# A recurrent block on one core: fewer and larger dt matmuls, transposes in four banks, W_out split inside the first step, another order at both ends

**Profile.** One profiled execution on the slowest core, in us unless ns is written; L12 is line 12 of the kernel. 1 busy time (PEld: TensorE's weight loads), 2 busy tenths in 40 slices (PEclk: granted clock), 3 DMA queues, 4 the chain that ended last, 5 costly groups with the idle time before them and its releaser, 6 DMA issues.

```text
span 2368.5 us, 51242 instructions
## 1 busy us (share of the span) xinstructions
PE 2303.3 (97%) x16720; PEld 1982.5 (84%) x16720; DVE 1832.0 (77%) x3361; ACT 1439.4 (61%) x3239; POOL 1144.1 (48%) x932
## 2 busy tenths in 40 slices
PE   6999999999959999999999999999999999999998
PEld 5777777777748888889888888888888888888897
DVE  6877878787857787777777778778777777777876
ACT  4555555656556665666666666666566666666663
POOL 3434343333303555555555555555555555555555
PEclk9999999999989999999999999999999999999999
DMA  6332323232333334443334444333444433344431
GB/s 207 114 109 97 126 92 130 92 130 92 113 129 109 117 126 154 150 145 125 117 117 139 156 138 150 117 117 117 155 156 136 134 117 117 129 160 141 152 117 54
DMA packets 158636, 301.48 MB, mean 127 GB/s; under 512 B 26512, under 2 KB 65424, under 8 KB 158096
## 3 DMA queue, kind: packets, MB, share of 16 engines
q1 hardware_dynamic: 158608, 301.13, 37.9%
HBM read 230.80 MB, written 70.29 MB: 127 GB/s over the span
## 4 chain that ended last, share of the span: by engine, by line
PE 66%; DMA 2%; ACT 1%; DVE 1%; issue 0%; POOL 0%; SPq 0%; POOLq 0%; ACTq 0%; DVEq 0%
PE s_proj L1628 26%; PE s_out L1628 15%; PE s_state_ps L1696 4%; PE s_state_ps L1628 4%; PE s_g_ps L1628 4%; PE s_pair L1711 3%; PE s_pair L1684 3%; PE s_out L1711 2%; PE s_pair L1726 2%; DMA ahead_w_in_raw<-cum_rows 2%; PE s_out L1726 2%; ACT ahead_w_in_raw L1306 1%; PE s_g_ps L1670 1%; PE s_pair L1736 0%; DMA s_gz<-in_L_attn_W_out 0%
## 5 line engine op out<-in xcount | busy, mean ns | idle before, releaser
L1628 PE MATMUL s_proj<-ahead_x_split,ahead_front 128*128 128x260 f32 (+1 forms) x5376 | 717.4, 288 | 26.4 <-DVE ahead_w_in_raw L1436 20.8
L1628 PEld LDWEIGHTS s_proj<-ahead_x_split,ahead_front 128*128 128x128 f32 x5376 | 672.5, 190 | 47.9 <-DVE ahead_w_in_raw L1436 21.3
L1436 DVE SCALAR_TENSOR_TENSOR ahead_w_in_raw<-s_proj,ahead_taps,ahead_w_in_raw 128x256 f32<-128x256 f32 x960 | 456.3, 481 | 175.7 <-ACT ahead_w_in_raw L1282 156.3
L1179 POOL TENSOR_TENSOR s_ct_grown<-s_ct_grown,s_ct 128x1024 f32<-128x1024 f32 x128 | 305.2, 2395 | 140.3 <-DMA s_ct_grown<-grow_rows 119.1
L1306 ACT ACTIVATE ahead_w_in_raw<-ahead_w_in_raw,s_cum 128x128 f32<-128x128 f32 x1024 | 325.2, 389 | 55.7 <-DMA ahead_w_in_raw<-cum_rows 55.3
L1282 ACT ACTIVATE ahead_w_in_raw<-s_proj,ahead_tap_bias,ahead_taps 128x256 f32<-128x256 f32 x320 | 179.8, 562 | 280.2 <-DVE s_xs L1447 146.8
L1628 PE MATMUL s_out<-s_wo_hi,s_y_hi 128*128 128x512 f32 x512 | 203.7, 398 | 1.4 <-DVE s_y_lo L1502 1.4
L1628 PE MATMUL s_out<-s_wo_hi,s_y_lo 128*128 128x512 f32 x512 | 203.1, 397 | 0.0
L1628 PE MATMUL s_out<-s_wo_lo,s_y_hi 128*128 128x512 f32 x512 | 202.4, 395 | 0.0
L1205 POOL TENSOR_TENSOR s_gz<-s_xs,s_gz 128x512 f32<-128x512 f32 x128 | 165.2, 1302 | 64.5 <-DVE s_xs L1496 64.5
L786 PE MATMUL f_ps_k<-ahead_front 128*128 128x512 f32 x768 | 182.9, 394 | 6.1 <-DVE ahead_front L606 6.1
(11 more groups left out here) (185 smaller groups left out, 4604.1 us busy)
## 6 DMA issues: line engine op xcount, KB each, us to landing
ahead_w_in_raw<-cum_rows SPq DMA_DIRECT2D x128, 512.0 KB, 5.3
s_ct_grown<-grow_rows SPq DMA_DIRECT2D x128, 512.0 KB, 5.9
ahead_x_raw<-xh_cols SPq DMA_DIRECT2D x32, 520.0 KB, 4.2
ahead_x_raw<-xl_cols SPq DMA_DIRECT2D x32, 520.0 KB, 5.2
xh_cols<-ahead_front SPq DMA_DIRECT2D x16, 1024.0 KB, 4.5
xl_cols<-ahead_x_split SPq DMA_DIRECT2D x16, 1024.0 KB, 7.0
s_gate<-gate_rows SPq DMA_DIRECT2D x32, 512.0 KB, 7.3
s_residual<-in_L_attn_u SPq DMA_DIRECT2D x32, 512.0 KB, 8.4
```

The lines of the kernel that those rows point to most:

```text
L1179: nc.gpsimd.tensor_tensor(v, v, ct[:, c * P:(c + 1) * P].unsqueeze(1).to_broadcast([P, HALF, P]), ALU.mult)\
L1436: nc.vector.scalar_tensor_tensor(acc[:, q % 2, :], proj_ps[q % 2][:, t + 1:t + 1 + T], taps[:, j, t:t + 1], acc[:, q % 2, :], ALU.mult, AL ...
L1628: last = nc.tensor.matmul(out, a(k), b(k), start=(k == 0 and j == 0), stop=(k == blocks - 1 and j == 2))
```

**Starting point.**

| | us |
|---|---|
| median of 3 runs | 2370.4 |
| the profiled execution, its own time | 2370.25 |
| span of its trace | 2368.5 |
| TensorE (PE) busy | 2303.3 (97%) |
| TensorE weight loads (PEld), overlapping | 1982.5 (84%) |
| VectorE (DVE) busy | 1832.0 (77%) |
| ScalarE (ACT) busy | 1439.4 (61%) |
| GpSimd (POOL) busy | 1144.1 (48%) |

**Task.**

```python
xn = layernorm(u)
# branch s: a selective state-space model, D_INNER=1024, D_STATE=128, 16 heads of 64
zxbcdt = xn @ W_in                                   # z | xBC | dt
dt = softplus(zxbcdt[..., -16:] + dt_bias)
xBC = silu(causal_conv4(xBC, conv_w) + conv_b)       # x | B | C
A = -exp(A_log)
y = ssd(x * dt[..., None], A * dt, B, C, chunk)      # decays are exp of running sums of A*dt
y = (y + x * D) * silu(z)
s = (y * rsqrt(mean(y * y) + eps) * norm_w) @ W_out
# branch g: a feed-forward gate
xr, xk = mu * xn + (1 - mu) * xn_of_the_previous_token
g = silu(sigmoid(xr @ W_r.T) * (square(relu(xk @ W_k.T)) @ W_v.T))
out = u + s * g
```

**Patch.** In the FFN phase the high and low parts of dt are transposed (four transposes into 128 columns of a bank) and added by VectorE, where before four matmuls with a 0/1 matrix did both. The running sums of all four chunks of 128 tokens are one matmul with 64 rows instead of four with 16 rows each, and turning them is one transpose instead of four. The transposes of the next input go to four banks, two of them those of the k product, instead of two in turn. In the first tile the weight transposes and the dt projection stand elsewhere.

In the SSM phase W_out is loaded into the x, residual and gate tiles instead of xs and gz, and its split goes from before step 0 into two places late in step 0; decays 0 to 3 of step 0 go into the step too, and step 0 loads the next x later. In the last step the states that nothing reads are left out, and the order of the last operations differs.

```diff
@@ FFN phase, tiles @@
-        cum_row = kr[0:N_HEAD, KD - 1, :]
-        grow_row = kr[0:N_HEAD, KD - 2, :]
+        cum_row = kr[0:C * N_HEAD, KD - 1, 0:P]
+        grow_row = kr[0:C * N_HEAD, KD - 1, P:2 * P]
+        AT_CUM = 2 * C * N_HEAD
+        AT_LAST = AT_CUM + C * N_HEAD
@@ FFN phase, SyncE: stores of the dt rows @@
         def row_tile(to, n):
-            return to[bass.ds(n * C, C), :, :].rearrange("c h l -> h c l")
+            return to[bass.ds(n * C, C), :, :].rearrange("c h l -> (c h) l")
...
             def store_rows(n):
...
-                sp_.dma_start(row_tile(cum_rows, n), cum_row.rearrange("h (c l) -> h c l", l=P)).then_inc(rows_stored, 16)
+                sp_.dma_start(row_tile(cum_rows, n), cum_row).then_inc(rows_stored, 16)
@@ FFN phase, ScalarE @@
-                    nc.scalar.activation(xt[:, k, 1:T + 1], (ps_x[k] if first_tile else ps_t[k % 2])[:, :], ACT.Copy)\
-                        .then_inc(xt_done, 1)
+                    nc.scalar.activation(xt[:, k, 1:T + 1], ps_x[k][:, :], ACT.Copy).then_inc(xt_done, 1)
...
             def dt_exp(n, first_tile):
-                act.wait_ge(dtt_done, n + 1)
+                act.wait_ge(dt_added, n + 1)
...
-                nc.scalar.activation(sp[:, 0, :], ps_t[1][:, 0:C * N_HEAD], ACT.Abs).then_inc(sp_act, 1)
-                nc.scalar.activation(sp[:, 5, :], ps_t[1][:, 0:C * N_HEAD], ACT.Copy).then_inc(sp_act, 1)
-                act.wait_ge(sp_act, 3 * n + 1)
+                nc.scalar.activation(sp[:, 0, :], sp[:, 5, :], ACT.Abs).then_inc(sp_act, 1)
+                act.wait_ge(sp_act, 2 * n + 1)
...
             def cum_rows_out(n):
...
-                nc.scalar.activation(cum_row, ps_t[0][0:N_HEAD, :], ACT.Copy).then_inc(cumrows_done, 1)
+                nc.scalar.activation(cum_row, ps_t[0][0:C * N_HEAD, 0:P], ACT.Copy).then_inc(cumrows_done, 1)
...
-                        if not first_tile and m == KD - 2:
+                        if not first_tile and m == KD - 1:
...
-                        if not first_tile and m == KD - 1:
...
-                    if c == 1:
+                    if c == 0:
@@ FFN phase, VectorE @@
+            def add_parts(n, first_tile):
+                dve.wait_ge(dtt_done, n + 1)
+                if not first_tile:
+                    dve.wait_ge(dt_set, n)
+                v = ps_t[1][:, 0:AT_CUM].rearrange("p (c two h) -> p two c h", two=2, h=N_HEAD)
+                raw = sp[:, 5, :].rearrange("p (c h) -> p c h", h=N_HEAD)
+                nc.vector.tensor_copy(raw, v[:, 0, :, :]).then_inc(dt_copied, 1)
+                dve.wait_ge(dt_copied, n + 1)
+                nc.vector.tensor_tensor(raw, v[:, 1, :, :], raw, ALU.add).then_inc(dt_added, 1)
@@ FFN phase, VectorE, body: between squares and softplus @@
+                add_parts(n, first_tile)
@@ FFN phase, TensorE, turn @@
-                        pe.wait_ge(sp_act, 3 * n - 1)
-                    pe.wait_ge(xt_done, n * KD + k - 1)
+                        pe.wait_ge(dt_added, n)
+                    if k == 2:
+                        pe.wait_ge(kr_done, n * KD)
...
-                        last = nc.tensor.transpose(ps_t[k % 2][:, c * P:(c + 1) * P], xn[:, c, k * P:(k + 1) * P],
+                        last = nc.tensor.transpose(ps_x[k][:, c * P:(c + 1) * P], xn[:, c, k * P:(k + 1) * P],
@@ FFN phase, TensorE @@
             def dt_columns(n, first_tile):
-                if first_tile:
-                    pe.wait_ge(consts_set, 7 + n_batch)
-                else:
+                if not first_tile:
...
-                    last = nc.tensor.matmul(ps_t[1][:, c * N_HEAD:(c + 1) * N_HEAD], dt_raw[:, c * P:(c + 1) * P],
-                                            both[:, :], start=True, stop=True)
+                    last = nc.tensor.transpose(ps_t[1][:, 2 * c * N_HEAD:2 * (c + 1) * N_HEAD],
+                                               dt_raw[:, c * P:(c + 1) * P], ident[0:2 * N_HEAD, 0:2 * N_HEAD])
...
             def sums(n, last_tile):
...
-                    pe.wait_ge(xt_done, (n + 1) * KD + 3)
-                for c in range(C):
-                    last = nc.tensor.matmul(ps_t[0][0:N_HEAD, c * P:(c + 1) * P], decay_in[:, c // 2, c % 2, :], tri[:, :],
-                                            start=True, stop=True)
-                last.then_inc(cumr_done, 1)
+                    pe.wait_ge(xt_done, (n + 1) * KD + 1)
+                nc.tensor.matmul(ps_t[0][0:C * N_HEAD, 0:P], decay_in[:, :, :, :].rearrange("p r c h -> p (r c h)"),
+                                 tri[:, :], start=True, stop=True).then_inc(cumr_done, 1)
...
             def turn_sums(n, last_tile):
...
-                    pe.wait_ge(xt_done, (n + 2) * KD)
+                    pe.wait_ge(xt_done, (n + 1) * KD + 2)
...
-                for c in range(C):
-                    at = C * N_HEAD + c * N_HEAD
-                    last = nc.tensor.transpose(ps_t[1][:, at:at + N_HEAD], cum_row[:, c * P:(c + 1) * P],
-                                               ident[0:N_HEAD, 0:N_HEAD])
-                last.then_inc(cumt_done, 1)
+                nc.tensor.transpose(ps_t[1][:, AT_CUM:AT_LAST], cum_row, ident[0:C * N_HEAD, 0:C * N_HEAD])\
+                    .then_inc(cumt_done, 1)
@@ FFN phase, TensorE, body @@
-                    if m == (3 if first_tile else 2):
+                    if not first_tile and m == 2:
...
+                    if first_tile and m == 0:
+                        for k in range(KD):
+                            turn_weight("r", k)
...
-                    if first_tile and m < 2:
+                    if first_tile and m == 2:
...
-                            turn_weight("rv"[m], k)
+                            turn_weight("v", k)
...
+                    project_dt(n, first_tile)
@@ SSM phase, W_out staging @@
-        wo_raw = [xs[:, :, :].rearrange("p c d -> p (c d)").rearrange("p (j d) -> p j d", d=DM), gz[:, :, :]]
+        wo_raw = [ahead.x_raw[:, 0:4 * DM].rearrange("p (j d) -> p j d", d=DM), residual[:, :, :], gate[:, :, :]]
+        WO_AT = [(0, 0), (0, 1), (0, 2), (0, 3), (1, 0), (1, 1), (2, 0), (2, 1)]
+
+        def wo_block(j):
+            return wo_raw[WO_AT[j][0]][:, WO_AT[j][1], :]
@@ SSM phase, SyncE, load_rest of step 0 @@
+                    sp_.wait_ge(S["wo_lo_set"], XT)
@@ SSM phase, SyncE, before the steps @@
+            sp_.wait_ge(S["dec_stored"], 16 * N_FFN)
+            load_columns(0, True)
...
-            sp_.wait_ge(S["dec_stored"], 16 * N_FFN)
-            load_columns(0, True)
+            load_cum(0, 1, True)
...
-            for i in range(2):
-                sp_.dma_start(wo_raw[i], wov[:, i * QT:(i + 1) * QT, :]).then_inc(S["wo_loaded"], 16)
...
-            for i in range(1, 4):
+            for i, at in enumerate((0, 4, 6)):
+                sp_.dma_start(wo_raw[i], wov[:, at:at + (4, 2, 2)[i], :]).then_inc(S["wo_loaded"], 16)
+            for i in range(2, 4):
@@ SSM phase, SyncE, body: load_x of step 0 goes behind load_grow(n, 3) @@
+                if not first_tile and not last_tile:
...
+                if not last_tile:
...
+                if first_tile:
+                    sp_.wait_ge(S["wo_lo_set"], 4)
+                    load_x(n + 1)
@@ SSM phase, GpSimd, body and after the steps @@
-                decay_state(n, 1, first_tile)
-                decay_state(n, 2, first_tile)
+                if not last_tile:
+                    decay_state(n, 1, first_tile)
+                decay_state(n, 2, first_tile, last_tile)
...
-                decay_state(n, 3, first_tile)
+                if not last_tile:
+                    decay_state(n, 3, first_tile)
...
+            gate_y(N - 1, 3)
...
-            gate_y(N - 1, 3)
@@ SSM phase, ScalarE, conv_tanh and z_tanh @@
-                elif q == 0 and first_tile:
-                    act.wait_ge(S["wo_lo_set"], XT)
...
             def z_tanh(n, u, first_tile):
...
-                if first_tile:
-                    act.wait_ge(S["wo_lo_set"], XT)
-                else:
+                if not first_tile:
@@ SSM phase, ScalarE @@
+            def split_high(j):
+                if j == 0:
+                    act.wait_ge(S["g_stored"], 16 * (N_FFN + 3))
+                    act.wait_ge(S["rows_stored"], 16 * N_FFN)
+                    act.wait_ge(S["grow_stored"], 16 * N_FFN)
+                    act.wait_ge(S["wo_loaded"], 48)
+                nc.scalar.activation(wo_hi[:, j, :], wo_block(j), ACT.Copy,
+                                     scale=norm_cols[:, j:j + 1]).then_inc(S["wo_hi_set"], 1)
+
+            def first_step(decays, parts=()):
+                for u in decays:
+                    decay(0, u)
+                for j in parts:
+                    split_high(j)
@@ SSM phase, ScalarE, body: decays 0 to 5 of step 0 behind conv_tanh 1, 2, 3, conv_in 5, conv_tanh 5, b_copy @@
+                if first_tile:
+                    first_step([0])
...
-                decay(n, 4)
+                if not first_tile:
```

(109 more changed lines are left out.)

**Effect.** The kernel now needs 1.4% less time.

The changed kernel takes 2337.03 us, the median of 4 runs (2334.83 to 2339.11), beside 2370.08 us for the kernel before: a ratio of 0.986 (95% interval 0.9843 to 0.9877), 33 us less. The forecast was 2315 us with 2301 to 2334; the direction was right and the size was 22 us off.

The account below looks back on a forecast made before the run. TensorE was taken to bound the kernel, busy 2303.3 of 2368.5 us. FFN phase 35, between the phases 16 and end 5 sum to 56 us less, so 2314 us; predicted 2315, 8 times in 10 between 2301 and 2334.

Parts of the forecast that it names:

- Between the phases: Start of SSM phase: TensorE's 20.8 us wait and 3 us of low clock go, about 8 us new waits; net 16.
- The end: Last SSM step: two state products of about 0.9 us dropped, 2.9 us sum of squares covered, earlier y_low 1; 5 to 6.
- every matmul taken out of the FFN phase shortens the step: FFN phase: TensorE has almost no gaps there, so each matmul removed shortens the step; part of the 35 us.
- the sums: FFN phase: four row-sum matmuls become one, so three quarters of 16.8 us go, 12.6 us.
- the turns: FFN phase: one turn of the row sums replaces four, 6.7 us become about 1.7, a gain of 5.
- the dt columns: FFN phase: 128 matmul records become 64 transpose records of about 105 ns, 16.9 us become 6.7, a gain of 10.
- the copy of the transposes: FFN phase: four banks remove TensorE's 4.6 us of waits for the copy of xt.
- The two additions of the parts of dt on VectorE stay off the path: FFN phase: the two additions on VectorE, which is 77% busy, stay off the path; no size given.
- The first tile: First FFN tile: weight transposes fill TensorE's 6.1 us gap, of which 3 us were counted.
- The first term: FFN phase: fewer row sums, turns and dt work, no copy waits, and a filled first-tile gap; together 35 us.

**Why the prediction was right in direction and wrong in size.**

**The main cause of the 33 us.** The larger part is the second phase: with that phase changed alone the kernel took 2348.4 us, 21.9 less than before, and with the first phase changed alone 2358.5, 11.8 less. The traces put the first of these on two places. With the W_out split inside step 0, TensorE's wait of 20.8 us between the phases is gone: from its first projection of step 0 to the chunk products it takes 18.6 us instead of 38.8, and loses 5.4 in the rest of the step, 14.8 net. The end is 7.0 us shorter in that kernel and 3.0 in the fully changed one. The split and the new order at the end were not run apart.

**Between the phases.** I had put 16 us on this, with 8 us of new waits in step 0; 14.8 net is near. The largest wait in step 0 is now 6.05 us, ahead of a group of transposes that had waited 3.55 us before. In VectorE's list four low parts of W_out stand ahead of the convolution result that these transposes need, and two of the four were held up by GpSimd, 4.2 us in all.

**The step that failed: every matmul taken out of the FFN phase shortens the step.** I had summed 35 us, 27.6 of them from the sums, the turns and the dt columns, because TensorE had almost no gaps there; the first phase changed alone gave 11.8. The work did go. In busy time the three gave 9.9, 2.4 and 10 us where 12.6, 5 and 10 were forecast; the turn was mis-sized, as four in a row had been busy for 0.41 us and one alone takes 0.27. The input transposes gave more than forecast, 0.58 us a step. Together 1.97 us a step came off, near the 2.0 of the forecast (12.6 + 5 + 10 + 4.6 for the copy of the transposes, over 16 steps), and the period of a step should have fallen by as much, some 30 us in all. It fell by 0.63. A second loop through the other engines is nearly as long as TensorE's list. As the traces show it, it goes over the input transposes, their copy, the difference on GpSimd, the mixes and gate products on VectorE, the high parts and the relu on ScalarE, the squares, the tanh of r, and the next transposes. The products r, k and v are four blocks of 12 matmuls each, and TensorE meets the loop at three places, ahead of the third v block (0.57 us), the third k block (0.27 and 0.13) and the third r block (0.35): 1.32 us of each step's saving turned into waits there.

This was shown from two sides. With the row-sum matmul issued four times, 0.66 us more work a step, the period was 39.68 us against 39.66 and the whole 2337.3 us against 2337.0. Then VectorE's list was reordered, with no work removed: two gate products stand behind the mix of r, whose high parts ScalarE takes ahead of the relu, and another gate product stands earlier; ScalarE's Abs and Exp of dt were moved one tanh later. The period fell to 38.83 and the whole to 2329.2 us. With Abs and Exp moved alone the period had stayed at 39.69, so the gain is not theirs. Which members of the loop are the long ones was not tried one by one.

The waits of before gave a hint that I took for a saving: TensorE waited 0.3 us in each of 15 steps for ScalarE's copy of the transposes. Its weight loads of k also waited for the relu in 13 of the steps:

```profile
PEld f_ps_k L786 <- ACT f_kr L513: 2.8, 13, 0.2
```

So it already touched the loop. ScalarE's and VectorE's busy shares, 61% and 77%, say nothing about how long a chain through both is. The Trainium skill, page "Perfetto Trace Analysis", section "Optimization Strategies", advises to optimise the engines that block the critical path when the matmul engine idles for them; the trace agrees, since the reordering of VectorE gained 0.83 us a step.

**The two additions of the parts of dt on VectorE stay off the path.** Right as far as the traces go: they take 0.22 us each and no wait of TensorE ends on them. That the earlier Abs and Exp hold up the tanh of r was a theory of mine that fell: with them put back the r blocks took 8.66 us, as with them early.

**The first tile.** I counted 3 us for TensorE's gap of 6.1 us ahead of the first k product, where it waits for VectorE's mix; the stretch to the first dt columns was 0.4 us shorter. The waits for that mix are 3.1 us in all now, but the dt projection, moved behind the k blocks, made the dt columns wait 3.5 us for ScalarE, and two waits of 1.6 and 1.5 us are new.

**The end.** I forecast 5 to 6 us. The profiled run shows 3.0 (51.2 to 48.2 us from the last chunk products); the kernel with the second phase alone changed shows 44.2 for the same stretch, 7.0 less. The code there is the same. GpSimd's timelines differ in one landing; first the changed kernel, then the other:

```profile
2307.93 2.40 POOL L1192 TENSOR_TENSOR s_ct_grown<-s_ct_grown,s_ct 128x1024 f32<-128x1024 f32 x1 [2.10 <-DMA s_ct_grown<-grow_rows]
2312.63 2.38 POOL L1192 TENSOR_TENSOR s_ct_grown<-s_ct_grown,s_ct 128x1024 f32<-128x1024 f32 x1 [2.30 <-DMA s_ct_grown<-grow_rows]
2314.95 2.51 POOL L1218 TENSOR_TENSOR s_gz<-s_xs,s_gz 128x512 f32<-128x512 f32 x2
```

```profile
2320.22 4.72 POOL L1190 TENSOR_TENSOR s_ct_grown<-s_ct_grown,s_ct 128x1024 f32<-128x1024 f32 x2 [2.15 <-DMA s_ct_grown<-grow_rows]
2324.90 2.51 POOL L1216 TENSOR_TENSOR s_gz<-s_xs,s_gz 128x512 f32<-128x512 f32 x2
```

In the changed kernel GpSimd waits 2.30 us more for the last grow rows. The gating of y, the high part and y_low follow late, and TensorE waits 1.9 us for y_low. The granted clock of that stretch is 0.79, and the next 12 output matmuls take 4.62 us where the other kernel's take 3.00; first its stretch and its matmuls, then the other's:

```profile
2314.00:2322.00 8.00, 6.08 (x46) 4.75 (x43) 3.84 (x7) 2.79 (x5) 6.43 (x6) 0.79 0.01 4
2318.06 4.62 PE s_out L1669 x12
```

```profile
2328.15 3.00 PE s_out L1667 x12
```

The four other kernels tried have the same end, and its length goes with that wait: 48.7 us with 1.9 us of it, 45.9 with 0.9, 45.1 and 44.7 with none. So the term was right within what this wait decides; what sets the landing was not tried.

**Taken together.** 35 + 16 + 5 us were forecast. In the profiled run 13.7 came in the first phase (0.4 to the first dt columns, 9.1 in the steps, 4.2 behind them), 14.8 between the phases and in step 0, and 3.0 at the end. The first term carries nearly all of the miss.

**What to carry to other kernels.**

Before summing up the matmuls that a change removes, follow one step's loop through the other engines and take its length: the saving on the fullest engine ends where that loop begins. Small repeated waits of the fullest engine (0.3 us in every step) were the sign of it here. To price a saving, add the same work again and see whether the time moves; if it does not, reorder the other engines' lists, what the waiting instruction needs first. Work moved into a busy step should stand behind what the fullest engine waits for: here four splits stood ahead of one convolution result, and TensorE waited 6.05 us for it.

**What the runs showed of the hardware.**

- A VectorE operation with two SBUF inputs slows beside a GpSimd operation. The first four low parts of W_out took 0.75, 2.84, 0.74 and 2.83 us; each of the two long ones started while a GpSimd product (2.80 and 2.49 us) was running and ended 0.54 us after it. The four low parts that ran while GpSimd was idle took 0.74 us each, so 4.2 us were lost. The Trainium skill, page "SBUF — State Buffer", section "SBUF: two separate sides", says that such a VectorE operation and a GpSimd operation that reads SBUF exclude each other for the whole instruction, and that whichever starts first goes first; the trace agrees, as the two long ones ended only behind the GpSimd products.
- Small fp32 matmuls cost TensorE by count more than by size. Before, the 8 records (single instructions in the trace) of the 16-column dt matmuls took 0.99 us of a step and the 8 records of the 128-column row sums 0.98. Four transposes of 32 columns are 4 records where four such matmuls are 8, and 8 more of them in a row took 0.50 us, 62 ns each; 6 more records of the row-sum matmul took 0.66 us, 110 ns each.
- After a wait of TensorE the granted clock was lower for a while. With the 1.9 us at the end it was 0.79 over the 8 us around the wait, and 12 output matmuls took 4.62 us against 3.00 without the wait; as a mean of the two levels, 1.2 and 2.4 GHz, that is an estimated 3.4 us at the lower one. Behind the 6.05 us in step 0 it was 0.64 over 8 us, and 24 projection matmuls took 5.20 us where the same number just before the wait took 3.09.
